# Routing constants ahead of the attention loop, half of the second variance on ScalarE, and earlier biases and scalings in a mixture-of-experts kernel

## The diff under test

The routing constants are built before GpSimd's loop, the one that ScalarE needs first; ScalarE scales it before its loop too. The clearing of `gathered` goes from GpSimd to VectorE. The variance of the second tile of a pair is taken on ScalarE, as a sum of squares about the mean; the mean comes as one more column (264 to 265) through the attention matmul and x1. ScalarE's conversions of the first expert's weights go from steps 8 to 15 to steps 14 to 21. In the third part the bias of tile 0 moves from chunk 3 to 2 and that of tile 1 from 6 to 5, the scaling from chunk 4 to 2 and from 7 to 5.

```diff
-            const(pool.memset(gathered[:], 0.0))
...
+            for part in (2, 0, 1, 3, 4, 5, 6, 7, 8):
+                routing_constants(part)
+
             def step1(s):
-                if s < 9:
-                    routing_constants(s)
...
                     pool.wait_ge(mv2_made, p + 1)
+                    pool.wait_ge(ssq2_made, p + 1)
                     pool.wait_ge(rows1_made, p)
                     pool.tensor_scalar(var2[:, r], mv2[:, r, :, 1], 1.0, EPS, ALU.mult, ALU.add)
-                    pool.tensor_scalar(nmean2[:, r], mv2[:, r, :, 0], -1.0, 0.0, ALU.mult, ALU.add).then_inc(var2_made, 1)
+                    pool.tensor_scalar(nmean2[:, r], x1[:, p % X1, :, ROW], float(D) ** 0.5, 0.0, ALU.mult, ALU.add).then_inc(var2_made, 1)
...
# ScalarE
+            act.wait_ge(routing_consts, 1)
+            for k in range(TOP_K):
+                act.activation(iota_slot[:, k], iota_odd[:], ACT.Copy, scale=(0.5 / P, -0.5 / P)[k]).then_inc(iota_scaled, 1)
...
+                if due(s, 4):
+                    p = s - 4
+                    act.wait_ge(x1_made, p + 1)
+                    if p > 1:
+                        act.wait_ge(var2_made, p - 1)
+                    act.activation(squares2[:, p % 2], x1[:, p % X1, 1, 0:D], ACT.Square, scale=float(D) ** -0.5, bias=x1[:, p % X1, 1, ROW:XW], accum_out=mv2[:, p % 2, 1, 1:2]).then_inc(ssq2_made, 1)
...
-                if 4 <= s < 4 + TOP_K:
-                    act.wait_ge(routing_consts, 4)
-                    act.activation(iota_slot[:, s - 4], iota_odd[:], ACT.Copy, scale=(0.5 / P, -0.5 / P)[s - 4]).then_inc(iota_scaled, 1)
...
-                if 8 <= s < 16:
-                    if s == 8:
+                if s >= STEPS - 8:
+                    i = s - (STEPS - 8)
+                    if i == 0:
                         act.wait_ge(w1_in, 16)
-                    if s == 12:
+                    if i == 4:
                         act.wait_ge(w2_in, 16)
-                    (w1_high, w2_high)[s // 4 - 2](0, 0, s % 4)
+                    (w1_high, w2_high)[i // 4](0, 0, i % 4)
...
-                    if c == 4:
+                    if c == 2:
                         scale(it, u, 0)
...
-                    if c == 7:
+                    if c == 5:
                         scale(it, u, 1)
...
# VectorE
+            dve.memset(wgT[:, :, E:EW], -float(D) ** -1.5).then_inc(padded, 1)
             dve.memset(zeros_bf[:], 0.0).then_inc(zeroed, 1)
+            dve.memset(gathered[:], 0.0).then_inc(gathered_zeroed, 1)
...
-                    for t in range(2):
-                        ins = dve.bn_stats(stat2[:, p % 2, t], x1[:, p % X1, t, 0:D])
-                    ins.then_inc(stats2_made, 1)
+                    dve.bn_stats(stat2[:, p % 2, 0], x1[:, p % X1, 0, 0:D]).then_inc(stats2_made, 1)
...
-                    for t in range(2):
-                        ins = dve.bn_aggr(mv2[:, p % 2, t], stat2[:, p % 2, t])
-                    ins.then_inc(mv2_made, 1)
+                    dve.bn_aggr(mv2[:, p % 2, 0], stat2[:, p % 2, 0]).then_inc(mv2_made, 1)
...
-                    if c == 3 and not (last and BODY - 4 < u < BODY - 1):
+                    if c == 2 and not (last and BODY - 4 < u < BODY - 1):
                         add_bias(it, u, 0)
-                    if c == 6 and not (last and BODY - 4 < u < BODY - 1):
+                    if c == 5 and not (last and BODY - 4 < u < BODY - 1):
                         add_bias(it, u, 1)
```

More of the change, by code:

```diff
@@ L64, in xattn_moe @@
     XW = ROW + 1
+    EW = E + 1
     XR = 8
@@ L134, in xattn_moe @@
         wk_sb = tmp("wk_sb", [P, 2, D])
-        wv_sb = tmp("wv_sb", [P, 2, ROW])
+        wv_sb = tmp("wv_sb", [P, 2, XW])
         ctx_sb = tmp("ctx_sb", [P, 2, 2 * P])
@@ L142, in xattn_moe @@
         bv_wide = tmp("bv_wide", [P, KD, P])
-        bv_sb = tmp("bv_sb", [P, ROW])
+        bv_sb = tmp("bv_sb", [P, XW])
         wqT = tmp("wqT", [P, KD, D])
@@ L149, in xattn_moe @@
         c_sb = tmp("c_sb", [P, B * KEYS])
-        v_sb = tmp("v_sb", [P, B, 2, ROW])
+        v_sb = tmp("v_sb", [P, B, 2, XW])
         wg_sb = tmp("wg_sb", [E, D])
@@ L154, in xattn_moe @@
         wg_mid = tmp("wg_mid", [E, D])
-        wgT = tmp("wgT", [P, KD, E])
+        wgT = tmp("wgT", [P, KD, EW])
         x_sb = tmp("x_sb", [P, XR, 2, XW])
@@ L160, in xattn_moe @@
         ssq = tmp("ssq", [P, 2, 2])
+        squares2 = tmp("squares2", [P, 2, D], BF16)
         var1 = tmp("var1", [P, 2, 2])
@@ L168, in xattn_moe @@
         pT = tmp("pT", [P, 2, P])
-        x1 = tmp("x1", [P, X1, 2, ROW])
+        x1 = tmp("x1", [P, X1, 2, XW])
         stat2 = tmp("stat2", [P, 2, 2, 6])
@@ L235, in xattn_moe @@
         xg_copied = sem("xg_copied")
+        ssq2_made = sem("ssq2_made")
         ssq_made, var1_made, rstd1_made = sem("ssq_made"), sem("var1_made"), sem("rstd1_made")
@@ L250, in xattn_moe @@
         mean_col_made = sem("mean_col_made")
+        gathered_zeroed = sem("gathered_zeroed")
         same_choice_made = sem("same_choice_made")
@@ L479, in step1 @@
                     pool.wait_ge(*stored(p))
-                    pool.tensor_scalar(rows[:, p % RR, 0], x1[:, p % X1, 0], rstd2[:, r, 0:1], shift2[:, r, 0:1], ALU.mult, ALU.add).then_inc(rows0_made, 1)
+                    pool.tensor_scalar(rows[:, p % RR, 0], x1[:, p % X1, 0, 0:ROW], rstd2[:, r, 0:1], shift2[:, r, 0:1], ALU.mult, ALU.add).then_inc(rows0_made, 1)
             for s in range(STEPS):
@@ L504, in _ @@
                 pool.wait_ge(x1_stored[ring], 16 * (PAIRS // X1 + 1))
+            pool.wait_ge(gathered_zeroed, 1)
             pool.wait_ge(slots_ready, 1)
@@ L626, in step1 @@
                     act.wait_ge(*stored(p))
-                    act.activation(rows[:, p % RR, 1], x1[:, p % X1, 1], ACT.Identity, scale=rstd2[:, p % 2, 1:2], bias=shift2[:, p % 2, 1:2]).then_inc(rows1_made, 1)
-                if 4 <= s < 4 + TOP_K:
-                    act.wait_ge(routing_consts, 4)
-                    act.activation(iota_slot[:, s - 4], iota_odd[:], ACT.Copy, scale=(0.5 / P, -0.5 / P)[s - 4]).then_inc(iota_scaled, 1)
+                    act.activation(rows[:, p % RR, 1], x1[:, p % X1, 1, 0:ROW], ACT.Identity, scale=rstd2[:, p % 2, 1:2], bias=shift2[:, p % 2, 1:2]).then_inc(rows1_made, 1)
                 if batch_due(s, 0) is not None:
@@ L759, in _ @@
             dve.tensor_copy(a_sb[:, :, :, KEYS:KEYS + E], g_ps.rearrange("p (k o e) -> p k o e", k=KD, o=1).to_broadcast([P, KD, B, E])).then_inc(small_copied, 1)
-            dve.tensor_copy(wgT[:], g_ps.rearrange("p (k e) -> p k e", k=KD)).then_inc(small_copied, 1)
+            dve.tensor_copy(wgT[:, :, 0:E], g_ps.rearrange("p (k e) -> p k e", k=KD)).then_inc(small_copied, 1)
             dve.tensor_copy(b1T[:], bank[0][:, 0:E * HC]).then_inc(small_copied, 1)
@@ L781, in value_gates @@
                 dve.wait_ge(wv_in, 48)
-                dve.tensor_copy(wv_sb[:, :, D:ROW], bank[4][:, 0:2 * E].rearrange("p (n e) -> p n e", n=2)).then_inc(vg_copied, 1)
-                dve.tensor_copy(bv_sb[:, D:ROW], bank[4][:, 2 * E:3 * E]).then_inc(vg_copied, 1)
+                dve.tensor_copy(wv_sb[:, :, D:XW], bank[4][:, 0:2 * EW].rearrange("p (n e) -> p n e", n=2)).then_inc(vg_copied, 1)
+                dve.tensor_copy(bv_sb[:, D:XW], bank[4][:, 2 * EW:3 * EW]).then_inc(vg_copied, 1)
             def values(two):
@@ L792, in values @@
                     for t in range(2):
-                        dve.tensor_tensor(v_sb[t * KEYS:(t + 1) * KEYS, b, t], bank[5 + 2 * two][made, 0:ROW], bv_sb[made], ALU.add).then_inc(values_made, 1)
+                        dve.tensor_tensor(v_sb[t * KEYS:(t + 1) * KEYS, b, t], bank[5 + 2 * two][made, 0:XW], bv_sb[made], ALU.add).then_inc(values_made, 1)
             n = 0
@@ L912, in step1 @@
                     for t in range(2):
-                        ins = dve.scalar_tensor_tensor(out=x1[:, p % X1, t], in0=ps_att[t][:, 0:ROW], scalar=pinv[:, r, t:t + 1],
-                                                       in1=x_sb[:, p % XR, t, 0:ROW], op0=ALU.mult, op1=ALU.add)
+                        ins = dve.scalar_tensor_tensor(out=x1[:, p % X1, t], in0=ps_att[t][:, 0:XW], scalar=pinv[:, r, t:t + 1],
+                                                       in1=x_sb[:, p % XR, t], op0=ALU.mult, op1=ALU.add)
                     ins.then_inc(x1_made, 1)
@@ L1154, in value_gates @@
                 pe.wait_ge(bv_wide_made, KD)
+                pe.wait_ge(padded, 4)
                 for c in range(2):
                     for h in range(KD):
-                        pe.matmul(bank[4][:, c * E:(c + 1) * E], wvT[:, h, c * P:(c + 1) * P], wgT[:, h, :], start=(h == 0), stop=(h == KD - 1))
+                        pe.matmul(bank[4][:, c * EW:(c + 1) * EW], wvT[:, h, c * P:(c + 1) * P], wgT[:, h, :], start=(h == 0), stop=(h == KD - 1))
                 for h in range(KD):
-                    ins = pe.matmul(bank[4][:, 2 * E:3 * E], bv_wide[:, h, :], wgT[:, h, :], start=(h == 0), stop=(h == KD - 1))
```

(5 more changed lines are left out.)

## The program it belongs to

```python
x = x + xattn(layernorm(x), ctx_768, Wq, bq, Wk, bk, Wv, bv)
x = x + ffn(layernorm(x), Wg, W1, b1, W2, b2)

def layernorm(x):
    return (x - mean(x)) / sqrt(var(x) + 1e-5)

def xattn(img, txt, ...):                       # one head of 256
    q, k, v = img @ Wq + bq, txt @ Wk + bk, txt @ Wv + bv
    return softmax(q @ k.T / 16) @ v

def ffn(x, Wg, W1, b1, W2, b2):                 # x: 4096 tokens x 256
    gates = softmax(x @ Wg.T)
    topw, topi = top_k(gates, 2)
    # each expert takes up to C = 1075 tokens, first choices before second ones
    h = gelu(buf @ W1[e] + b1[e])
    y = h @ W2[e] + b2[e]
    # each token adds the outputs of its experts, times their gates
```

## Where the time went without the edit

| stretch (us) | PE | DVE | ACT | POOL | PE clock |
|---|---|---|---|---|---|
| 0 to 20 (preparation) | 15.45 | 10.27 | 6.73 | 10.75 | 1.00 |
| 20 to 30 (steps) | 8.38 | 7.83 | 8.38 | 7.34 | 1.00 |
| 30 to 50 (steps) | 18.88 | 15.02 | 18.66 | 16.60 | 1.00 |
| 50 to 70 (steps with routing) | 16.11 | 18.44 | 16.31 | 14.02 | 1.00 |
| 70 to 90 | 14.42 | 16.30 | 10.64 | 10.20 | 0.78 |
| 90 to 110 (end of routing) | 14.38 | 16.91 | 5.94 | 3.05 | 0.50, 0.57 |
| 200 to 300 (experts) | 100.00 | 57.15 | 44.75 | 48.38 | 1.00 |
| 500 to 520 | 19.89 | 10.53 | 7.71 | 7.37 | 1.00 |
| 530 to 540 | 0.95 | 0.42 | 0.51 | 3.50 | 0.76 |

### Its profile

One profiled execution on the slowest core, in us unless ns is written; L12 is line 12 of the kernel. 1 busy time (PEld: TensorE's weight loads), 2 busy tenths in 40 slices (PEclk: granted clock), 3 DMA queues, 4 the chain that ended last, 5 costly groups with the idle time before them and its releaser, 6 DMA issues. The chain is left out here.

```text
span 544.9 us, 11270 instructions
## 1 busy us (share of the span) xinstructions
PE 508.1 (93%) x3577; PEld 479.6 (88%) x3577; DVE 319.9 (59%) x910; ACT 250.0 (46%) x597; POOL 263.1 (48%) x309
## 2 busy tenths in 40 slices
PE   6998875899999999999999999999999999999990
PEld 5876653589999999999999999999999999999990
DVE  5578978846565475556656555664665557553340
ACT  2788954234453454344444434543445345433330
POOL 6588654070364535554454544555546445453332
PEclk9999995599999999999999999999999999999996
DMA  7646333144434245223431452244243422322221
GB/s 221 232 135 185 131 128 130 40 120 140 109 80 106 38 118 135 42 51 112 126 61 34 116 126 53 42 127 116 47 118 75 109 38 46 55 40 28 30 24 20
DMA packets 41777, 50.18 MB, mean 92 GB/s; under 512 B 6167, under 2 KB 37495, under 8 KB 41743
## 3 DMA queue, kind: packets, MB, share of 16 engines
q0 software_dynamic: 14944, 18.05, 18.8%
q1 hardware_dynamic: 25439, 31.18, 17.4%
q10 hardware_dynamic: 1360, 0.53, 0.4%
HBM read 32.14 MB, written 17.59 MB: 91 GB/s over the span
## 5 line engine op out<-in xcount | busy, mean ns | idle before, releaser
L532 POOL DMA_INDIRECT out_dram<-y_out,unit_token x72 | 118.4, 1644 | 196.4 <-DMA out_dram<-y_out,unit_token 93.4
L669 ACT ACTIVATE h_f<-bank,b1T 128x384 f32<-128x384 f32 (+1 forms) x192 | 106.9, 559 | 180.8 <-PE bank L1302 178.9
L1039 DVE CAST h_hi<-h_f 128x384 fp32r<-128x384 f32 (+1 forms) x192 | 70.1, 365 | 163.0 <-ACT h_f L669 160.9
L1319 PE MATMUL bank<-w_hi,h_hi 128*128 128x256 f32 (+1 forms) x576 | 164.4, 285 | 0.1
L1321 PE MATMUL bank<-w_hi,h_lo 128*128 128x256 f32 (+1 forms) x576 | 162.3, 282 | 0.0
L1320 PE MATMUL bank<-w_lo,h_hi 128*128 128x256 f32 (+1 forms) x576 | 162.2, 282 | 0.0
L1298 PE MATMUL bank<-in_hi,w_hi 128*128 128x384 f32 (+1 forms) x384 | 125.6, 327 | 0.2
L1302 PE MATMUL bank<-in_lo,w_hi 128*128 128x384 f32 (+1 forms) x384 | 125.3, 326 | 0.0
L1299 PE MATMUL bank<-in_hi,w_lo 128*128 128x384 f32 (+1 forms) x384 | 125.3, 326 | 0.0
L1320 PEld LDWEIGHTS bank<-w_lo,h_hi 128*128 128x128 f32 (+1 forms) x576 | 104.7, 182 | 0.7
L1319 PEld LDWEIGHTS bank<-w_hi,h_hi 128*128 128x128 f32 (+1 forms) x576 | 104.5, 181 | 0.8 <-DVE h_lo L1044 0.3
(11 more groups left out here) (162 smaller groups left out, 546.5 us busy)
## 6 DMA issues: line engine op xcount, KB each, us to landing
w_raw<-in_L_ffn_W_dram SPq DMA_DIRECT2D x16, 1024.0 KB, 5.3
rows_scratch<-rows SPq DMA_DIRECT2D x8, 528.0 KB
out_dram<-x SPq DMA_DIRECT2D x16, 256.0 KB
x_sb<-in_x_dram SPq DMA_DIRECT2D x15, 256.0 KB, 3.6
out_dram<-y_out,unit_token POOLq DMA_INDIRECT x72, 3.9
b_wide<-in_L_ffn_b_dram SPq DMA_DIRECT2D x8, 128.0 KB, 3.2
gathered<-rows_scratch,unit_token POOLq DMA_INDIRECT x63, 2.9
wq_sb<-in_L_xattn_Wq_dram ACTq DMA_DIRECT2D x1, 256.0 KB, 3.6
```

The costliest lines, as they stand in the source:

```text
L532: pool.indirect_dma_start(out[:, :], bass.IndirectOffsetOnAxis(ap=unit_token[0:n_rows, u, j:j + 1], axis=0), y_out[0:n_rows, j, :], None, ...
L669: act.activation(h_f32[:, chunk % 3, 0:N], ps_up[chunk % 3][:, 0:N], ACT.Gelu, bias=cols(b1T, HC * e + c, 1)).then_inc(gelu_made, 1)
L1039: dve.tensor_copy(h_hi[u % 2][:, c, 0:N], h_f32[:, chunk % 3, 0:N]).then_inc(h_hi_made, 1)
L1319: pe.matmul(to, hi, w2_hi[par][:, c, :], start=(c == 0), stop=False)
```

## Timing with the edit

Faster: a run takes 0.77% less time than it did.

The changed kernel takes 543.69 us (median of 5 runs, 543.26 to 544.33) against 547.61 us of the kernel before (median of 5): a ratio of 0.9923, with an interval of 0.9901 to 0.9945. The forecast was 541.0 us. The profiled execution has a span of 541.7 us, 3.2 less than before.

The account below looks back on a forecast made before the run. Bounds: GpSimd and ScalarE early, VectorE from 50 to 70 us, TensorE in the experts, then the addition chain. First part 5 us plus end 2 us is 7, half a microsecond held back: 541.0 us, between 537.5 and 544.5.

Parts of the forecast that it names:

- the end of the kernel: Chain of output additions at the end: tiles scaled two chunks sooner let the chain catch up, 2 us gained.
- the experts' length: Expert part: TensorE is busy throughout and the reordered biases have slack, so the length stays.
- the gain of 5 us in the attention part: First part, attention loop with routing: gains 5 us, and all behind it starts sooner by that.
- Constants: Early attention steps: building constants before the loop saves 0.8 us in each of about four steps, 3 us.
- stays near 3.4 us a step: ScalarE in early steps: loses two scalings and weight conversions, gains a square per pair, gives nothing beyond.
- VectorE's relief: Routing steps: one statistics instruction and a short aggregate fewer per pair, about 0.45 us in some five steps, 2.3 us.
- The strongest way to a slower kernel: GpSimd queues behind ScalarE's square: 0.7 us more in 16 steps, 11 us lost, time 551 us; slower has chance 0.04.
- The clearing of `gathered` on VectorE: Before the loop: the clearing reaches into VectorE's preparation and costs 0.3 us.

## Looking back

### Why the prediction was right in direction and too large in size

**Main cause of the gain: the end of the kernel, as forecast.** The kernel went from 547.61 to 543.69 us. With only the old places of the biases and scalings put back it took 546.67 us, a ratio to the kernel before of 0.9987 against 0.9923: nearly all the measured gain hangs on them. In the traces they are worth 2.00 us of the 3.13 by which the last addition moved (423.02 against 421.02 us from the input cast of the first expert unit, with which the third part begins, to the start of the last addition). Each output addition waits for the one before to land, some 4.6 us from start to start. The late scaling of the second tile of the fourth unit from the end let this chain fall behind, and it never caught up: in the kernel before the last unit's first tile was scaled by 526.36 us and added at 528.63. In the changed kernel it is scaled by 524.55 and added at 525.37. With the early places in that one unit alone the way from the cast to the last addition took 421.53 us, and with them in every unit but that one 423.04. The forecast said 2 us for this; it called the unit the third from the end, and it is the fourth. The mechanism is right, the size in part luck, as the next paragraph shows. The Trainium skill, DMA: Bandwidth & Descriptors, section Anatomy of one DMA, says that a DMA issued by GpSimd has a fixed cost of about 2 us, most of it the receipt of the last write. The traces agree that the wait is for landing, not for the engine: GpSimd works 1.55 us on the last unit's first addition and then waits 3.07 us for it, more than the page's fixed cost.

**A part the forecast did not have.** It held the experts' length to stay. With the late scaling, ScalarE's third scaling of the next unit waited 4.2 us for an addition to land, the gelus stood behind it, and TensorE waited 0.33 us for the first of them. TensorE's products from the input cast on took 416.19 us with the old places and 415.22 with the early ones, so part of the 2 us is TensorE's time and not only the chain's. Put in numbers, the last unit's first tile was scaled 411.40 us after the cast before the change and 410.90 after it, and its addition began 2.27 and 0.82 us behind the scaling. So of the 1.82 us won behind the cast (422.84 to 421.02) the chain's catching up is 1.45, TensorE and ScalarE in front of it 0.50, and 0.13 is lost again in the last two additions. Against the kernel with the old places put back it is 1.14 and 0.98 of 2.00, with 0.12 lost. That the total comes to the forecast 2 us owes something to this second term, which the forecast had put at nothing.

**What failed: the gain of 5 us in the attention part.** Of the 6.5 us forecast in all, 3.9 came (547.61 to 543.69 us). The attention part with the routing was to win 5 us. It won 0.99 us from the first pair's residual to the table of slots that ends the routing (85.12 to 84.13 us). The measured time lies in the stated range of 537.5 to 544.5 us all the same, near its upper end. Each term of the sum for this part was too large or was lost later:

- Constants, forecast 3 us from about four steps of 0.8 us. With the constants and their scaling put back into the steps, the stretch from the residual of pair 0 to that of pair 6 took 22.91 us instead of 21.84, so they are worth 1.07 us beside ScalarE's new square. With the square taken off ScalarE and the constants early it took 21.53 us, 1.38 less than the 22.91 before the change. From 30 us on only three of GpSimd's steps were long because of the constants, 4.24, 4.15 and 3.96 us against 3.36, so 2.3 us was the most to be had. They became 4.02, 3.66 and 3.39 us, and 4.02, 3.57 and 3.36 with the square off ScalarE. In the first of them GpSimd now waits for ScalarE's squares of the first variance, 0.50 us with the new square and 0.79 without it: taking work off GpSimd left a step in which it waits for another engine, where the forecast had brought every such step down to 3.36 us. Behind that, ScalarE with the square sets the pace at about 3.4 us; it is busy for 19.57 of the 20 us from 30 to 50, against 18.66 before. That ScalarE "stays near 3.4 us a step" was in the forecast; that it limits the gain there was not drawn from it.
- VectorE's relief, forecast 2.3 us in the routing steps. It is 0.94 us there (42.27 against 41.33 us from pair 6 to pair 15, with and without the second statistics on VectorE). VectorE is busy 2.2 us less from 45 to 86 us (33.35 against 35.55), but part of that has become waiting: 0.9 us for TensorE's product before the residual, where no such wait shows with the statistics on VectorE. And it is gone by the slots: 20.96 us from pair 15 on, against 19.98 with the square back on VectorE. The whole square is worth 0.35 us less than nothing to the slots (84.13 against 83.78), and the time with it back on VectorE is the same, 543.45 us.
- What takes it back stands on ScalarE. The last pair's transposed softmax is copied there, and on that copy wait its attention product, the table products behind it and the third chunk's counts. ScalarE's rows between the softmax and the copy, in the kernel before and in the changed one:

```profile
82.44 0.59 ACT L627 ACTIVATE rows<-x,shift,rstd 128x264 f32<-128x264 f32 x1
82.93 0.21 ACT L584 ACTIVATE gexp<-gsub 128x32 f32<-128x32 f32 x1
83.05 0.76 ACT L573 ACTIVATE tokens_hot<-tile_hot,row 128x576 bf16<-128x576 bf16 x1
83.72 0.24 ACT L592 COPY pT<-bank 128x128 f32<-128x128 f32 x1
```

```profile
80.50 0.49 ACT L636 ACTIVATE squares<-x 128x256 bf16<-128x256 f32 x1
...
81.00 0.59 ACT L642 ACTIVATE rows<-x,shift,rstd 128x264 f32<-128x264 f32 x1
81.50 0.21 ACT L593 ACTIVATE gexp<-gsub 128x32 f32<-128x32 f32 x1
81.62 0.76 ACT L582 ACTIVATE tokens_hot<-tile_hot,row 128x576 bf16<-128x576 bf16 x1
82.28 0.60 ACT L571 CAST w_hi<-w_raw 128x512 fp32r<-128x512 f32 x1
82.79 0.25 ACT L601 COPY pT<-bank 128x128 f32<-128x128 f32 x1
```

The softmax ends 1.94 us sooner than before (the next row starts at 80.50 instead of 82.44), the copy starts only 0.93 us sooner: the square and one weight conversion, 0.50 us each, stand between. With the conversions moved behind the last counts the copy came 0.56 us sooner and the slots 0.59; the time stayed, 543.64 us. The forecast gave the moved conversions no price; they have one where another engine waits for the next instruction of the list.

**What did not happen.** The strongest way to a slower kernel, GpSimd's queue behind the square at 0.7 us in each of 16 steps, did not come: the most that one of its steps up to 48 us grew by is 0.17 us (3.46 against 3.29), because the square is ready 0.03 to 0.11 us after the inverse deviation that GpSimd works on meanwhile. The clearing of `gathered` on VectorE, forecast to cost 0.3 us, shows no cost: the first pair's residual starts at 22.34 us, before the change at 22.51.

**What stays open.** The times say 3.5 us for the places in the units (0.9987 less 0.9923), the traces 2.0; the intervals of the two ratios leave room for 1.5 to 5.4. Of the 2.00 us, 1.49 hang on the one unit; the rest is near the scatter of that stretch (420.95 to 421.34 us in kernels with the same places). That in this unit the second tile counts, and not the first, is read from the waits. What the early constants cost in the preparation was not isolated. A kernel with both the square back and the conversions later was not tried.

### What to carry to other kernels

In a serial chain of transfers at the end, go back link by link to the last one that still waited for something other than the transfer before it: what let the chain fall behind can lie several units earlier, and moving the biases and scalings of one unit there is worth more than the busy shares suggest. Before moving work onto an engine with idle time, look at what stands behind it in that engine's list and who waits for it; the idle time of ScalarE at 82 us lay before and after the one copy that mattered. When an edit's effect is below the scatter of the times, cut the traces at instructions that both kernels have: here the stretches of the attention part repeated within 0.05 us, and the whole expert part within 0.4, while times scattered by 1 us and more.

### What the runs showed that was not expected

Between the slots and the first unit's input cast the same instructions took 7.18 to 7.99 us. TensorE bridges the wait for the gathered rows with 48 small products, at a granted clock of 0.50 (1.2 GHz) at first, after a stretch from about 80 us on in which it worked in bursts, with gaps, at that level. The later the clock rises, the longer they take, and the first transposes come after them. In the kernel with the early places in one unit only the clock was at its full level (2.4 GHz) by 107 us, and they took 6.39 us; with the constants back in the steps it rose at 110 us, and they took 7.61 us (timeline of TensorE and the stretch of 107 to 108 us, with the granted clock third from the end):

```profile
105.00 6.39 PE L1187 MATMUL bank<-zeros_bf 128*128 128x256 bf16 x48
...
113.16 0.44 PE L1341 MATMUL bank<-ident,gathered 128*128 128x128 f32 x2 [0.25 <-DMA gathered<-rows_scratch,slot_token]
...
107.00:108.00 1.00, 1.00 (x11) 0.90 (x10) 1.00 (x3) 0.00 (x0) 0.50 (x1) 1.00 0.00 0
```

```profile
105.63 7.61 PE L1186 MATMUL bank<-zeros_bf 128*128 128x256 bf16 x48
...
107.00:108.00 1.00, 1.00 (x7) 0.67 (x6) 0.97 (x3) 0.00 (x0) 0.00 (x0) 0.50 0.00 0
```

An early rise doesn't win all of that: in the first of these two kernels the transposes of the third tile then waited 0.25 us for gathered rows and started at 113.16 us, as in the changed kernel (113.18), where the small products had taken 6.73 us.

This is where the 0.59 us went that the later conversions had won, in the execution that was profiled: there the products took 7.57 us. Whether every run loses as much is not shown. The Trainium skill, TensorE: Matmul & The Clock Gate, section The HAM clock gate, says that the point at which the clock rises varies, since what watches the engine's activity doesn't start with the kernel. The traces here agree that it varies: in the four kernels that don't differ ahead of the experts the small products took 6.39, 6.65, 6.73 and 7.28 us. Why it does, no run shows.

The products that build the token table did not feel the clock: 16 of them took 4.36 us at 0.50 (before, at 86.18 us), and eight took 2.25 us at 1.00 (at 71.08 us). The attention products did feel it: four of them took 2.10 us at 78.93 us in the changed kernel, where the clock had fallen to 0.50 at 77 us (before the change at 81), and 1.32 us at 78.89 us in the kernel with one unit early, where it fell just before 80. The residual behind them started at 81.37 and 81.33 us all the same, and the slots came 20.96 and 20.94 us after the last pair's residual, so the earlier fall cost nothing up to there.
